# Gates prepared at other experts, and a smaller handicap for the expert steps in the engines' orders

**Profiler page.** The page is one execution under the profiler, slowest core; times in us unless marked ns, Lnnn a source line. Parts: engine busy times, 40 slices in busy tenths (PEclk is TensorE's granted clock), DMA queues, the critical chain, the costliest instruction groups (busy, mean ns, idle before and its releaser), DMA issues.

```text
span 2371.4 us, 47178 instructions
## 1 busy us (share of the span) xinstructions
PE 2090.9 (88%) x17952; PEld 1696.0 (72%) x17952; DVE 1443.0 (61%) x3558; ACT 1100.6 (46%) x1447; POOL 874.5 (37%) x709
## 2 busy tenths in 40 slices
PE   1677999999899898999989899898989999999876
PEld 1455777777777777777777677777767777777765
DVE  5446666667566565756656576675657656665441
ACT  2333645536354453635445364454535445453332
POOL 0031334344343433434343343444433343433523
PEclk9888999999999998999999999999999999999987
DMA  2010111101101110101110110111110111110101
GB/s 107 1 41 5 37 41 41 41 28 41 33 23 41 42 41 25 40 19 41 41 42 32 33 35 25 42 41 34 36 37 19 41 42 41 40 33 29 54 5 41
DMA packets 57512, 85.15 MB, mean 36 GB/s; under 512 B 5986, under 2 KB 24034, under 8 KB 57060
## 3 DMA queue, kind: packets, MB, share of 16 engines
q1 hardware_dynamic: 57316, 82.14, 11.1%
HBM read 77.40 MB, written 4.72 MB: 35 GB/s over the span
## 4 chain that ended last, share of the span: by engine, by line
PE 65%; DVE 20%; issue 9%; DMA 3%; ACT 2%; POOL 1%; SPq 0%; DVEq 0%; POOLq 0%; ACTq 0%
PE acc L1371 16%; PE one L1160 16%; PE bank L1251 9%; PE bank L1160 6%; PE one L1166 6%; PE one L1290 4%; PE bank L1256 3%; PE one L1329 2%; DMA x_in<-x_dram 2%; DVE B_sum L1009 2%; DVE q_st_A L1046 1%; DVE shift_A L1056 1%; PE bank L1223 1%; DVE F_stats L991 1%; PE acc L1363 1%
## 5 line engine op out<-in xcount | busy, mean ns | idle before, releaser
L821 POOL TENSOR_TENSOR scratch<-scratch,gate_rows 128x512 f32<-128x512 f32 x512 | 661.3, 1300 | 932.3 <-ACT scratch L903 721.3
L1371 PE MATMUL acc<-direct,scratch 128*128 128x128 f32 x4096 | 571.4, 284 | 5.0 <-POOL scratch L821 5.0
L1371 PEld LDWEIGHTS acc<-direct,scratch 128*128 128x128 f32 x4096 | 530.2, 195 | 58.4 <-POOL scratch L821 7.6
L903 ACT ACTIVATE scratch<-one,direct 128x512 f32<-128x512 f32 x512 | 351.4, 687 | 470.4 <-PE one L1160 467.6
L874 ACT ACTIVATE scratch<-bank 128x1024 f32<-128x1024 f32 (+1 forms) x384 | 348.5, 919 | 242.6 <-PE bank L1251 131.0
L1056 DVE TENSOR_REDUCE shift_A<-bank 128x4 f32<-128x1024 f32 x256 | 310.1, 1222 | 132.1 <-PE bank L1251 131.9
L1160 PE MATMUL one<-F_hi,w_hi 128*128 128x512 f32 x512 | 249.0, 486 | 5.7 <-DVE q_st_B L1062 5.7
L857 ACT ACTIVATE signed_hi<-bank,const 128x1024 fp32r<-128x1024 f32 (+1 forms) x176 | 185.2, 1070 | 146.1 <-PE bank L1223 81.7
L1160 PE MATMUL one<-F_lo,w_hi 128*128 128x512 f32 x512 | 207.7, 406 | 0.0
L1160 PE MATMUL one<-F_hi,w_lo 128*128 128x512 f32 x512 | 207.6, 405 | 0.0
L1256 PE MATMUL bank<-mask_bf,pick_bf 64*128 64x160 bf16 x2048 | 151.7, 241 | 0.0
(11 more groups left out here) (176 smaller groups left out, 3599.3 us busy)
## 6 DMA issues: line engine op xcount, KB each, us to landing
gate_rows<-gates_far_F SPq DMA_DIRECT2D x256, 256.0 KB, 3.4
x_in<-x_dram SPq DMA_DIRECT2D x16, 256.0 KB, 3.3
out<-F_resid SPq DMA_DIRECT2D x16, 256.0 KB, 2.4
scratch<-split_raw_dram SPq DMA_DIRECT2D x1, 2180.0 KB, 10.2
gates_far_F<-gates_t SPq DMA_DIRECT2D x128, 4.0 KB
direct<-direct_dram SPq DMA_DIRECT2D x1, 1946.0 KB
scratch<-wave_phase_dram SPq DMA_DIRECT2D x1, 640.0 KB, 4.2
scratch<-wave_amp_dram SPq DMA_DIRECT2D x1, 640.0 KB, 5.1
```

The lines of the kernel that those rows point to most:

```text
L821: nc.gpsimd.tensor_tensor(slot, slot, gate_rows[:, e % GATE_SLOTS, :], ALU.mult).then_inc(sig[s, "hid_gated"].sem, 1)
L903: nc.scalar.activation(hid[:, n % HID_SLOTS, :], one_bank(t, "hidden", s, e, c), ACT.Relu, bias=d_col("b1", at=n)).then_inc(sig[s, "hid_re ...
L1371: last = mm(by_block(acc[:, :])[:, j, :], hid[:, n % HID_SLOTS, block_tokens(j)], d_col("w2", DIM, n * DIM), start=False, stop=(n == FC * ...
```

**Starting point.**

| what | value |
|---|---|
| time, median of 3 runs | 2373.62 us (2373.41 to 2375.15) |
| time of the profiled execution | 2373.22 us |
| its span | 2371.4 us |
| TensorE busy (PE) | 2090.9 us, 88% |
| VectorE (DVE), ScalarE (ACT), GpSimd (POOL) busy | 1443.0, 1100.6, 874.5 us |
| mean granted TensorE clock | 0.954 of full speed |
| chain of waits that ended last | PE 65%, DVE 20%, issue 9% |
| PE busy in 140 us of the loop (1500 to 1640 us) | 128.28 us |

**Computes.**

```python
x = x + attn_a(layernorm(x))        # 16 heads, softmax over the whole sequence
x = x + ffn(layernorm(x))           # mixture of experts ("F1")
x = x + attn_b(layernorm(x), ...)   # 8 heads, window of 32, then layernorm and GELU layer ("B")
x = x + ffn(layernorm(x))           # the same experts and weights ("F2")

def ffn(x):
    logits = x @ Wg + bg                               # 8 experts
    topk_vals, topk_idx = top_k(logits, 2)
    topk_w = softmax(topk_vals)
    h = relu(einsum('bsd,edf->bsef', x, W1) + b1)      # f = 256, all 8 experts
    eo = einsum('bsef,efd->bsed', h, W2) + b2
    mixed = sum(take(eo, topk_idx) * topk_w)
    return layernorm(mixed + x) * gamma + beta
```

**Change tried.** The handicap of the experts' lane goes from 16 to 8. The preparation of F2's gates, which rides in F1's experts, has its step `lo` (the low half of the split activations) at expert 7 instead of 6, together with the logits, the routing and the turn of the gates. The preparation of F1's gates, which rides in F2's experts, has its `stats` at expert 4 instead of 3, and its `lo` and `logits` at expert 6 instead of 5, together with the routing and the gates.

```diff
-PATIENCE = (0, 1, 16)
+PATIENCE = (0, 1, 8)
...
-RIDE = {F2: {5: (("stats", 0,), ("norm", 0,),), 6: (("turn", 0,), ("lo", 0,),), 7: (("logits",), ("route",), ("gates",),)}, F1: {3: (("stats", 0,),), 5: (("norm", 0,), ("turn", 0,), ("lo", 0,), ("logits",),), 6: (("route",), ("gates",),)}}
+RIDE = {F2: {5: (("stats", 0,), ("norm", 0,),), 6: (("turn", 0,),), 7: (("lo", 0,), ("logits",), ("route",), ("gates",),)}, F1: {4: (("stats", 0,),), 5: (("norm", 0,), ("turn", 0,),), 6: (("lo", 0,), ("logits",), ("route",), ("gates",),)}}
```

**Estimate beforehand.** TensorE was taken as the loop's bound, busy 128.28 of 140 us; gains of about 1.5 and 0.5 us less a 1.3 us charge net 0.7 us in each of eleven passes, about 8 us: 2366 us, between 2337 and 2394 us.

**Effect.** New time over old: 0.9745, so faster.

The changed kernel takes 2313.64 us, the median of 4 runs (2311.15 to 2318.33), against 2374.39 us before (4 runs). The ratio is 0.9745, with a 95% interval of 0.9728 to 0.9763: 61 us faster. The profiled execution took 2314.36 us; its span is 2312.5 us against 2371.4 us.

What follows compares the result with a forecast made beforehand.

Steps and rivals of the forecast that it cites:

- TensorE's order is the bound: In the loop: TensorE is busy for 128.28 of 140 us, so a new order can win only part of 11.7 us.
- F1's routing: At F1's gates, where TensorE loses up to 1.7 us: moves for certain, gives about 1.5 us back per pass.
- TensorE's wait before B's first max: TensorE waits 3.3 us for k_st_B, some 3 us more go at the lower clock; most of this wait stays.
- the later place of F2's `lo`: F2's chain at expert 7, ahead of the first hidden product: a charge of 1.3 us per pass.
- The net is 0.7 us in each of eleven passes: Whole loop: the gains less the charge leave 0.7 us per pass, about 8 us in all, giving 2366 us.
- the turn of the loop: TensorE's idle time where one loop pass turns to the next: 3.7 us, claimed to stay.
- The gain of 0.5 us for the smaller handicap: End of the pass: fewer expert pairs are left alone there, 0.5 us won per pass.
- Its way to a lower time: Before k_st_B: if the new order fills the hole, 3.3 us and the slow matmuls go too, reaching 2335 us.

**Why the prediction was wrong.**

The main cause of the measured outcome is the engines' order in the last third of each loop pass, where B's attention and experts 3 to 7 of F2 (the second expert layer) are woven together. TensorE's waits fell from 11.2 to 7.2 us a pass, and the pass from 140.4 to 135.8 us; the first two thirds kept TensorE's order and its time within 0.04 us. Two single steps of that order show it. With the routing of F1 (the first expert layer) put two score steps later on ScalarE in the changed kernel, it took 2349.9 us instead of 2313.6; with one expert product on TensorE put back behind B's first max steps it took 2350.4 us. Each undoes over half of the 61 us (36 to 37 us by the medians, 33 to 34 us by the ratios to the kernel before). They are not two shares of it: together they would be more than the whole. Moved alone into the kernel before, neither changed the time measurably (2374.2 and 2374.7 us), and no run has both moves in it, so that these two steps would be enough is not shown.

Point by point:

- The prediction held that TensorE's order is the bound, and that only waits could be won. Right: 48.7 of the 58.9 us between the two profiled spans are idle time.
- It said that what moves is F1's routing, and gave it and its wait of 1.7 us at the gates 1.5 us a pass. Right in place and size: the wait is gone, as the exponential of F1's routing now passes ScalarE before it is due. It was not seen that this is worth next to nothing by itself: with that one step moved in the kernel before, the gates' wait went, 0.6 us came back at the next step, and the time was 2374.2 us, as before.
- It expected most of TensorE's wait before B's first max, for VectorE's k_st_B, to stay. It did: 3.1 us became 2.2 us, and VectorE still stands 3.5 us at the load of the input tile x_in. That was priced as nothing, though the prediction itself had read that matmuls behind such a wait are slow. With one expert product put back into its old place in the changed kernel, the wait was 0.9 us longer and the pass 3.0 us.
- It charged 1.3 us a pass to the later place of F2's `lo` (VectorE's low half of the split activations), at expert 7. This step is plainly wrong: that half of the change alters no engine's order of steps, so it costs 0. `lo` stands in another place of the lane's written list, but each engine takes only its own steps from it, and those kept their order.
- The step that failed, as the prediction put it, was "The net is 0.7 us in each of eleven passes". Measured are 4.6 us a pass: 1.7 at the gates, 0.9 before B's first max, 0.9 at two small waits within B's attention (0.4 us each, at a score step and at an expert's hidden product) for which it had no term, 0.4 at the turn of the loop, which it said would stay, and 0.7 less busy time for the same matmuls (129.1 to 128.5 us a pass). The false charge of 1.3 us is the largest single error. The gain of 0.5 us for the smaller handicap was too small as well: it was priced by the expert pairs at the end of the pass, not by the holes that earlier pairs fill in B's attention.
- Outside of the eleven passes another 10.3 us were won, mostly in the pass before the loop, for which the prediction had no term.
- Its way to a lower time was a new order that fills the hole before k_st_B; there 3.3 us and the slow matmuls were to go, and it ended at 2335 us. Eleven times 3.3 us is 36 us, which leads to 2338 us without any slow matmul, so the figure holds hardly more than the hole, and the lower end of the range, 2337 us, was too high. The measured 2313.6 us lie below it by another way: the hole shrank by 0.9 us only, and the time at the lower clock hardly fell (9.9 to 9.6 us a pass), but several other waits went with it.

Behind all of it lies that the prediction priced the two parts one by one. Alone, the smaller handicap takes 2473.9 us (4.1% slower) and the new places 2380.4 us (no measurable change). The smaller handicap alone pulls the expert steps ahead from the start of the pass, and a pass takes 149.1 us. The new places alone keep TensorE's first two thirds and reorder the last as well, but leave the expert product behind B's first max steps and put F1's routing still later on ScalarE; the waits are 10.5 us a pass. Only both together give the order with 7.2 us of waits. Why the list scheduler's play comes out so was not taken apart.

**What to carry to other kernels.**

A change of a static schedule has no terms that can be priced apart: write out each engine's order before and after, and look only at the stretch that differs. A step moved into a hole leaves a hole where it was; count it as a gain only if something else stands there. And where TensorE's clock falls behind a wait, the wait costs more than its length: here 0.9 us more of it came with a pass 3.0 us longer.

**What the runs showed of the hardware.**

With one expert product moved back in the changed kernel, the wait before B's first max grew from 2.25 to 3.12 us a pass, the pass by 3.0 us, and the time at the 1.2 GHz level of the clock (the other level is 2.4 GHz) in that stretch from 2.1 to 5.8 us. The length of the wait does not decide this alone. The kernel before has the same wait of 3.1 us and 2.7 us at the lower level there. And with the product moved ahead in the kernel before, waits of 1.95 to 2.50 us were followed by an expert product at full speed (1.16 us) in nine passes and one of 2.59 us by one of 2.07 us, while in the changed kernel waits of 2.06 to 2.43 us were followed by one of 1.91 us in six of ten. What decides it was not found. Where the clock falls also varies between runs of one program: the four of the changed kernel have a mean granted clock of 0.950 to 0.957 within 7 us of time, so a few thousandths of it explain nothing, while the 0.935 to 0.943 of the four runs with the product moved back lie outside. The Trainium skill, "TensorE: Matmul & The Clock Gate", section "What's actually happening", says that a gate passes all or half of the clock's pulses by how busy TensorE has been recently; the records here, which hold only the shares 1.0 and 0.5, agree.

The wait at the turn of the loop is 3.8 to 4.9 us in all seven kernels whose pass has the old first two thirds, whatever stood around it. It splits in the passes shown: 3.7 us in one piece before, 2.0 and 2.4 us in two after. TensorE waits for nothing that the profile names there. The records of DMA packets have a hint: in these seven kernels a packet of the instruction queue starts within 1.5 us of the last matmul of the pass at each of ten turns, and in most a further one 3.3 to 5.2 us behind it, of some 11 to 12 such packets in a whole pass. The Trainium skill, "Runtime: NRT & Kernel Launch", section "Instruction fetch mechanics", says that a taken branch whose target has left the window of loaded instructions makes the engine fetch it before it goes on. The packets agree with it, but the records do not say which engine they are for, and no run changed the branch, so it is not shown that this is the cause.
